# Half-row score products, the router folded into the value and output products, and a new order of one image step

### Which function is being tuned?

```python
h = _L0_tok_ref(x, ...)                                  # normalise, project to 192
h = concatenate([cls_tok, h], axis=1)                    # 197 tokens
# attention, on _layernorm(h)
qkv = x @ W_qkv + b_qkv                                  # 12 heads of 16
q = q * cos + rotate_every_two(q) * sin                  # k likewise
scores = einsum('bhqd,bhkd->bhqk', q, k) / sqrt(hd)
probs = softmax(scores, axis=-1)
h = h + (probs @ v) @ W_out + b_out
# router, on _layernorm(h)
probs = softmax(xf @ switch_w + switch_b, axis=-1)
prob_max, routes = max(probs), argmax(probs)
# capacity, two-layer expert with gelu, y * prob_max, and h + that
```

### What does the change do?

The keys are kept once. A product now reads only the 64 rows of its head: `scores_t` and `maxima` issue four products of 64 rows for a pair of heads, alternately on the upper and the lower 64 rows, into two banks. One step of either takes both banks, so there are 6 steps for an image where there were 12, and step u waits until step u-1 has been read whole. One `exps` and one `largest` read 788 elements where they read 394.

The logits no longer come from a transposition of the tokens after attention. The router's 8 columns are multiplied into the output weights ahead of the loop and stand beside the value weights, so they fall out of the output product and of the values' product (200 columns where there were 192); ScalarE scales the second part (`near`), VectorE adds both (`lga`), GpSimd scales the sum and adds the bias. PE's `turned` and `logits`, ScalarE's `turned` and VectorE's `logits` go. The copies of the second queries move from VectorE to ScalarE, those of the keys go whole to VectorE. The order of calls in a step changes on all four engines (PE and VectorE shown). Ahead of the loop the weights are loaded in another arrangement and the folding is computed.

```diff
 SCALE = 64.0
-NW = 3 * D
 NF = D + EXPERTS
+W_SW, W_V = 2 * D, 2 * D + EXPERTS
+NW = 3 * D + EXPERTS
 REST2 = REST + 2
...
+                def logits():
+                    if on_d:
+                        pool.wait_ge(S["lga"], d + 1)
+                        pool.wait_ge(S["ln2_rstd"], d + 1)
+                        carried(pool)
+                        pool.tensor_tensor(lgm[:, :, :], lga[:, :, :], rec[:, p, :, D + 1:D + 2].broadcast_to([P, 2, EXPERTS]), ALU.mult).then_inc(S["lgm"], 1)
+                        pool.wait_ge(S["lgm"], d + 1)
+                        wait(pool, S["route"], 12 * d - 10)
+                        carried(pool)
+                        pool.tensor_tensor(lgs[:, :, :], lgm[:, :, :], bsb[:, :].unsqueeze(1).broadcast_to([P, 2, EXPERTS]), ALU.add).then_inc(S["lgs"], 1)
+
...
+                        wait(pool, S["near"], 2 * (a - 1))
+                        carried(pool)
+                        pool.wait_ge(S["ln1_rstd"], a + 1)
+                        carried(pool)
+                        pool.tensor_tensor(std1[:, p, :], mve[:, 0, :], rstd1[:, :], ALU.mult).then_inc(S["ln1_std"], 1)
...
                 def exps(u):
                     if on_c:
-                        g, kt = u // 2, u % 2
-                        act.wait_ge(S["st_ps"], 12 * c + u + 1)
-                        wait(act, S["ctx_ps"], 3 * (c - 1) + g // 2 + 1)
-                        act.activation(pt[:, kt, 2 * g:2 * g + 2, :].rearrange("p c n -> p (c n)"), ps[:, 2 + u % 2, 0:2 * TOK],
-                                       ACT.Exp, scale=HD ** -0.5).then_inc(S["exp"], 1)
+                        act.wait_ge(S["st_ps"], 6 * c + u + 1)
+                        wait(act, S["ctx_ps"], 3 * (c - 1) + u // 2 + 1)
+                        act.activation(pt[:, :, 2 * u:2 * u + 2, :].rearrange("p k c n -> p c k n"),
+                                       ps[:, 2:4, 0:2 * TOK].rearrange("p c (k n) -> p c k n", k=2), ACT.Exp, scale=HD ** -0.5).then_inc(S["exp"], 1)
...
+                def queries2(u):
+                    if on_c:
+                        act.wait_ge(S["q2_ps"], 2 * c + u + 1)
+                        wait(act, S["st_ps"], 6 * c)
+                        act.activation(q2t[:, 3 * u:3 * u + 3, 0:TOK], half7[:, 0:3, 0:TOK], ACT.Copy).then_inc(S["q2_cp"], 1)
...
+                        both = ps[:, 4, 0:2 * (D + EXPERTS)].rearrange("p (t c) -> p t c", t=2)
+                        act.activation(va[:, p, :, :, 0:HD], both[:, :, EXPERTS:].rearrange("p t (h r) -> p t h r", r=HD), ACT.Copy).then_inc(S["v_cp"], 1)
+                        act.wait_ge(S["ln1_std"], m + 1)
+                        wait(act, S["lga"], m - 1)
+                        for t in range(2):
+                            act.activation(near[:, p, t, :], both[:, t, 0:EXPERTS], ACT.Copy, scale=std1[:, p, t:t + 1]).then_inc(S["near"], 1)
...
                 def scores_t(u):
                     if on_c:
-                        g, kt = u // 2, u % 2
-                        pe.wait_ge(S["q2_cp"], 2 * c + (1 if g < 3 else 2))
-                        wait(pe, S["exp"], 12 * c + u - 1)
-                        for i in range(2):
-                            last = pe.matmul(ps[:, 2 + u % 2, i * TOK:(i + 1) * TOK], kms[:, 1 - p, g, i, kt * P:(kt + 1) * P],
-                                             q2t[:, g, 0:TOK], start=True, stop=True)
+                        pe.wait_ge(S["q2_cp"], 2 * c + (1 if u < 3 else 2))
+                        wait(pe, S["exp"], 6 * c + u)
+                        for kt in range(2):
+                            for i in range(2):
+                                r = slice(64 * i, 64 * i + 64)
+                                last = pe.matmul(ps[:, 2 + i, kt * TOK:(kt + 1) * TOK], kms[r, 1 - p, u, kt * P:(kt + 1) * P], q2t[r, u, 0:TOK],
+                                                 start=True, stop=True)
                         last.then_inc(S["st_ps"], 1)
...
-                            o = ps[:, 5, t * D:(t + 1) * D]
-                            pe.matmul(o, t2[:, 0, t * P:(t + 1) * P], wf32[:, 0, 0:D], start=True, stop=False)
-                            last = pe.matmul(o, t2[0:65, 1, t * P:(t + 1) * P], wf32[0:65, 1, 0:D], start=False, stop=True)
+                            o = ps[:, 5, t * NF:(t + 1) * NF]
+                            pe.matmul(o, t2[:, 0, t * P:(t + 1) * P], wf32[:, 0, :], start=True, stop=False)
+                            last = pe.matmul(o, t2[0:65, 1, t * P:(t + 1) * P], wf32[0:65, 1, :], start=False, stop=True)
...
-                            last = stacked(ps[:, 4, t * D:(t + 1) * D], p, t, 2 * D, D)
+                            last = stacked(ps[:, 4, t * NF:(t + 1) * NF], p, t, W_SW, NF)
...
                 def maxima(u):
                     if on_m:
-                        q, g = u // 6, u % 6
                         pe.wait_ge(S["q_cp"], 2 * m + (1 if u < 3 else 2))
-                        wait(pe, S["s_max"], 12 * m + u - 1)
-                        pe.matmul(ps[:, u % 2, 0:2 * TOK], qt[:, g, q * P:(q + 1) * P], kms[:, p, g, :, 0:TOK], start=True, stop=True).then_inc(S["s_ps"], 1)
+                        wait(pe, S["s_max"], 6 * m + u)
+                        for q in range(2):
+                            for i in range(2):
+                                r = slice(64 * i, 64 * i + 64)
+                                last = pe.matmul(ps[:, i, q * TOK:(q + 1) * TOK], qt[r, u, q * P:(q + 1) * P], kms[r, p, u, 0:TOK], start=True, stop=True)
...
                 keys(0)
                 scores_t(0)
                 queries2(1)
+                keys(1)
+                project(0)
                 scores_t(1)
-                project(0)
+                queries(0)
                 scores_t(2)
-                keys(1)
+                weighted(0)
+                maxima(0)
                 scores_t(3)
-                turned()
+                queries(1)
+                project(1)
+                maxima(1)
                 scores_t(4)
+                weighted(1)
                 scores_t(5)
-                weighted(0)
-                queries(0)
-                scores_t(6)
-                project(1)
-                queries(1)
-                scores_t(7)
-                maxima(0)
-                maxima(1)
-                scores_t(8)
+                maxima(2)
                 arrive()
-                scores_t(9)
-                maxima(2)
-                weighted(1)
+                weighted(2)
                 maxima(3)
-                scores_t(10)
-                scores_t(11)
+                embed(0)
+                context(0)
                 maxima(4)
-                embed(0)
+                embed(1)
+                context(1)
                 maxima(5)
-                weighted(2)
-                maxima(6)
-                logits()
-                maxima(7)
-                context(0)
-                embed(1)
-                maxima(8)
-                maxima(9)
-                context(1)
                 embed(2)
-                maxima(10)
                 context_turned()
-                maxima(11)
                 embed(3)
                 squares()
...
-                        dve.tensor_copy(dst[:, 3 * u:3 * u + 3, 0:TOK], (half7 if second else half6)[:, 0:3, 0:TOK]).then_inc(S[sem + "_cp"], 1)
+                def queries(u):
+                    if on_m:
+                        dve.wait_ge(S["q_ps"], 2 * m + u + 1)
+                        wait(dve, S["s_ps"], 6 * m)
+                        dve.tensor_copy(qt[:, 3 * u:3 * u + 3, 0:TOK], half6[:, 0:3, 0:TOK]).then_inc(S["q_cp"], 1)
 
                 def keys(u):
                     if on_m:
                         dve.wait_ge(S["k_ps"], 2 * m + u + 1)
-                        wait(dve, S["st_ps"], 12 * (m - 1))
-                        dve.tensor_copy(kms[64:P, p, 3 * u:3 * u + 3, 1, 0:TOK], half6[64:P, 0:3, 0:TOK]).then_inc(S["k_cpd"], 1)
+                        wait(dve, S["st_ps"], 6 * (m - 1))
+                        dve.tensor_copy(kms[:, p, 3 * u:3 * u + 3, 0:TOK], half6[:, 0:3, 0:TOK]).then_inc(S["k_cpd"], 1)
 
                 def largest(u):
                     if on_m:
-                        q, g = u // 6, u % 6
                         if u == 0:
                             wait(dve, S["m_lo"], m)
-                        dve.wait_ge(S["s_ps"], 12 * m + u + 1)
-                        dve.tensor_reduce(mx[:, q, 2 * g:2 * g + 2], ps[:, u % 2, 0:2 * TOK].rearrange("p (b n) -> p b n", b=2), AX.X, ALU.max).then_inc(S["s_max"], 1)
+                        dve.wait_ge(S["s_ps"], 6 * m + u + 1)
+                        dve.tensor_reduce(mx[:, :, 2 * u:2 * u + 2].rearrange("p q i -> p i q"), ps[:, 0:2, 0:2 * TOK].rearrange("p i (q n) -> p i q n", q=2),
+                                          AX.X, ALU.max).then_inc(S["s_max"], 1)
...
-                def logits():
-                    if on_d:
-                        dve.wait_ge(S["lg_ps"], d + 1)
```

(154 more changed lines are left out.)

50 lines of the change are left out of this document (11 added, 39 removed).

### What does the profiler show before the change?

The page is one execution under the profiler, slowest core; times in us unless marked ns, Lnnn a source line. Parts: engine busy times, 40 slices in busy tenths (PEclk is TensorE's granted clock), DMA queues, the critical chain, the costliest instruction groups (busy, mean ns, idle before and its releaser), DMA issues.

```text
span 2032.6 us, 67165 instructions
## 1 busy us (share of the span) xinstructions
PE 1788.2 (88%) x19494; PEld 1462.2 (72%) x19495; DVE 1610.4 (79%) x4636; ACT 1284.5 (63%) x2724; POOL 1332.5 (66%) x2244
## 2 busy tenths in 40 slices
PE   2479999999999999999999999998711399999998
PEld 2458787878787777778787878776411299988997
DVE  4578999999999999999999999997338666665664
ACT  0157777676767676777777676765222277766765
POOL 4356767676767677676767676763258467776775
PEclk9779999999999999999999999998555599999999
DMA  6022222231222222222222121210044111111110
GB/s 139 22 55 55 66 50 70 48 72 48 69 50 65 55 61 59 57 63 54 65 50 69 48 72 48 69 35 25 10 136 126 48 49 55 56 51 50 52 54 25
DMA packets 129558, 119.51 MB, mean 59 GB/s; under 512 B 11180, under 2 KB 123087, under 8 KB 129365
## 3 DMA queue, kind: packets, MB, share of 16 engines
q1 hardware_dynamic: 117102, 97.36, 20.2%
q0 software_dynamic: 12384, 21.21, 3.0%
HBM read 87.40 MB, written 35.59 MB: 61 GB/s over the span
## 4 chain that ended last, share of the span: by engine, by line
PE 83%; issue 6%; DVE 5%; DMA 2%; POOL 1%; ACT 1%; SPq 1%; POOLq 0%; DVEq 0%; ACTq 0%
PE ps L626 13%; PE ps L1401 9%; PE ps L1417 8%; PE ps L602 8%; PE ps L668 7%; PE ps L734 7%; PE ps L653 7%; PE ps L609 6%; PE ps L693 2%; PE ps L694 2%; PE ps L678 2%; PE ps L775 2%; PE ps L755 2%; PE ps L774 1%; DMA gb<-in_gr_dram 1%
## 5 line engine op out<-in xcount | busy, mean ns | idle before, releaser
L971 DVE TENSOR_REDUCE mx<-ps 128x2 f32<-128x394 f32 x768 | 410.4, 554 | 28.2 <-PE ps L734 27.9
L484 ACT ACTIVATE pt<-ps 128x394 f32<-128x394 f32 x768 | 356.1, 494 | 75.0 <-PE ps L653 69.0
L626 PE MATMUL ps<-wfs,xs 121*128 121x193 f16 x3072 | 307.3, 251 | 14.1 <-DVE xs L925 12.2
L385 POOL TENSOR_TENSOR qks<-qk,qks 128x192 f16<-128x192 f32 x256 | 154.3, 623 | 225.8 <-ACT qks L510 225.8
L626 PEld LDWEIGHTS ps<-wfs,xs 121*128 121x128 f16 x3072 | 271.9, 99 | 25.5 <-issue 14.6
L653 PE MATMUL ps<-q2t,kms 128*128 128x197 f16 x1536 | 247.5, 249 | 9.0 <-ACT pt L484 2.2
L734 PE MATMUL ps<-kms,qt 128*128 128x394 f16 x768 | 237.8, 337 | 4.9 <-DVE mx L971 4.8
L1526 DVE TENSOR_TENSOR hl<-hf,hh 128x512 f16<-128x512 f32 x171 | 119.0, 696 | 154.3 <-ACT hh L1323 154.3
L1401 PE MATMUL ps<-xt,w1s 128*128 128x256 f16 x1710 | 200.6, 276 | 1.8 <-issue 1.8
L602 PE MATMUL ps<-wst,t 128*128 128x384 f16 (+1 forms) x1280 | 190.9, 288 | 5.0 <-DVE rb L977 4.9
L1294 POOL DMA_INDIRECT out_dram<-orow,xr x114 | 146.7, 1287 | 65.1 <-issue 51.6
(11 more groups left out here) (245 smaller groups left out, 4554.5 us busy)
## 6 DMA issues: line engine op xcount, KB each, us to landing
xb<-in_xt_dram SPq DMA_DIRECT2D x64, 741.1 KB
xr<-records SPq DMA_DIRECT2D x57, 196.0 KB, 2.5
hp<-hx SPq DMA_DIRECT2D x64, 96.0 KB
hr<-hp SPq DMA_DIRECT2D x64, 96.0 KB
f<-in_L_ffn_w_dram SPq DMA_DIRECT2D x8, 576.0 KB
wr<-in_wr_dram SPq DMA_DIRECT2D x1, 3630.0 KB
hp<-hx SPq DMA_DIRECT2D x64, 51.0 KB
hr<-hp SPq DMA_DIRECT2D x64, 51.0 KB
```

The source lines that it names most:

```text
L385: pool.tensor_tensor(qks[:, 1 - p, t, HEADS * w:HEADS * (w + 1), 1 + w, :], src[:, w, :, :], hi[:, w, :, :], ALU.subtract).then_inc(S["qk_ ...
L484: act.activation(pt[:, kt, 2 * g:2 * g + 2, :].rearrange("p c n -> p (c n)"), ps[:, 2 + u % 2, 0:2 * TOK], ACT.Exp, scale=HD ** -0.5).then ...
L626: last = pe.matmul(ps[:, 6, t * 256:t * 256 + D + 1], xs[:, a, k, t * P:(t + 1) * P], wfs[:, w, k, :], start=(k == 0 and j == 0), stop=(k ...
L971: dve.tensor_reduce(mx[:, q, 2 * g:2 * g + 2], ps[:, u % 2, 0:2 * TOK].rearrange("p (b n) -> p b n", b=2), AX.X, ALU.max).then_inc(S["s_ma ...
```

### What were the times without the change?

| | |
|---|---|
| median of 3 runs | 2033.29 us (2027.78 to 2035.71) |
| the profiled execution | 2034.42 us, span 2032.6 us |
| busy share of the span | PE 88%, VectorE 79%, GpSimd 66%, ScalarE 63% |
| mean granted TensorE clock | 0.935 |

### What happened to the run time?

The kernel now needs 3.5% less time.

The changed kernel takes 1959.41 us (median of 4 runs, 1957.25 to 1959.67) where the kernel before takes 2030.53 us beside it: a ratio of 0.9648, 95% interval 0.9618 to 0.9679. It is 71 us faster. The forecast was 1885 us, 147 us faster, in a range of 1825 to 1960 us: the measured time lies at its very edge, with about half of the gain.

The account below looks back on a forecast made before the run. The prediction took VectorE to bound the images' stage: 17.0 us of work plus about 1.2 us of stalls, 18.2 us a step, 2.3 less; over 64 images 147 us off 2033, about 1885 us, range 1825 to 1960.

Parts of the forecast that it names:

- The price of the score products: Images' stage, PE: the two score products take 7.5 us an image; if upper and lower rows overlap, up to 3.7 goes.
- PE loses 1.4 us for the logits: Images' stage, PE: the logits' products, 1.4 us for each image, go, and the transpositions before them, given no size.
- PE then needs 15 to 16 us: Images' stage: PE's need for an image after the change if the products overlap; about 18.5 us without the overlap.
- VectorE becomes the limit: Images' stage, likelier case: VectorE, left with 17.0 us of work an image after about 18.8, bounds the step.
- About 1.2 us of stalls: Images' stage: added to each step because no engine order is free of waits and score banks no longer alternate.
- The other side: Twelve hand-overs a step each make PE and reader wait about 0.4 us: 1.3 us slower, about 2115 us; slower: chance 0.07.
- The sum: Images' stage: VectorE's 17.0 us plus about 1.2 us of stalls give 18.2 us a step, 2.3 us less.

### Why was the prediction wrong: the direction held, the size did not?

The main cause of the outcome: the two products of a pair of heads, on the upper and the lower 64 rows, run on TensorE (PE) at once, and the gain hangs on that; but the overlap freed 1.76 us of a step and not the 3.7 us forecast, and new waits took 2.1 us back. A step is one turn of the images' loop, 20.60 us before and 19.49 us after. With both products put on the same rows, all else as changed and the meeting of VectorE and GpSimd described below kept out, the kernel took 2040.33 us, 1.0028 times the kernel before (interval 1.0009 to 1.0046), with an images' stage of 1302.7 us where the kernel before has 1294.9; with the overlap it took 1959.41 us, the stage 1231.9 us. Without the overlap nothing of the gain is left: what the router's removal frees is paid back in new waits. The router's removal and the new order of calls were not run by themselves; their shares below are read from the spacing of PE's matmuls.

Point by point:

- **The price of the score products: 7.5 us of PE's time for an image, of which up to half, 3.7 us, may go.** This is the step that failed. The 7.5 us were the busy times of the lines of `scores_t` (653) and `maxima` (734), 161.5 and 153.1 us over 42 images. A busy time counts each matmul to its end (248 and 333 ns), while the next one starts after 85 or 167 ns. In the chain of waits of the kernel before, over exactly one step, these lines hold 11.7% and 11.3% of 20.66 us, 4.75 us:

```profile
by line: PE ps L626 19.6%; PE ps L602 12.4%; PE ps L653 11.7%; PE ps L668 11.7%; PE ps L734 11.3%; PE ps L609 8.9%; PE ps L693 3.7%; PE ps L678 3.2%; PE ps L694 3.2%; PE ps L775 3.0%; PE ps L755 2.5%; PE ps L774 2.1%; PE ps L634 1.9%; PE ps
```

  From start to start they held 5.05 us with their waits, and after the change 3.29 us: 1.76 us gone, not 3.7. The overlap itself is nearly whole: by the starts in the trace two products on different rows follow each other by 3 to 4 ns, the next two by 92 ns. But a set of four, the products of a pair of heads, takes 0.275 us and not 0.17 to 0.18. Nine of the 12 sets are followed by products on all rows, and then 177 ns pass behind the last two instead of 82: about as much more as a weight load takes (94 ns), 0.9 us a step. Two sets that stand directly ahead of another lose as much to waits: with the exponentials cut to half their elements they took 0.18 us. The Trainium skill says in "Perfetto Trace Analysis", section "Identifying the Most-Contended Engine", that matmul busy time is no good measure of how close TensorE is to its limit, and points to the busy share of the weight loads: by these rows it fell from 78.99 to 67.64 us of 100. In "TensorEngine Tiling (Array Packing)", section "Key Properties", it says that a change of the tiling mode drains TensorE. The 95 ns at each change agree with that, though no run here tells a drain from a weight load that merely could not start earlier.
- **PE loses 1.4 us for the logits, and the transpositions before them.** 1.48 us went for both, but that the number fits is luck: the 1.4 us were the busy time of the logits alone, which held 1.17 us from start to start. The transpositions, which had no price, held 0.37 us, and the wider output product took 0.05 us more.
- **PE then needs 15 to 16 us, and VectorE becomes the limit with 17.0 us of work.** VectorE's work was right: 87.89% of a step of 19.49 us is 17.1 us. The limit was not. With 0.4 us taken off each of VectorE's six maxima, the kernel gained 11 us (1948.66 us). PE's order needed about 17.4 us: 20.60 less 1.76 and 1.48.
- **About 1.2 us of stalls, since the score banks are no longer used in turn.** This term had no working, and it was 2.1 us, on PE. Three waits for exponentials hold most of it: about 0.75, 0.27 and 0.45 us from start to start. That the missing second bank makes them, and not the new order of calls, is argued and was not run. With the exponentials cut to half their elements the kernel took 1919.39 us, 40 us less, and then waited for VectorE's maxima. The rest is other short waits and the weight loads where products on all rows are followed by half-row ones.
- **The other side: each of the twelve hand-overs costs 0.4 us, and the kernel is slower, at 2115 us.** The mechanism was there, in 3 hand-overs of 12; the other nine cost under 0.2 us each, most of them with other work in between.
- **The sum, 17.0 us of VectorE's work and 1.2 us of stalls, 18.2 us a step.** Measured: 17.4 us of PE's order and 2.1 us of waits and open loads, 19.5 us. Of the 1.3 us that the forecast missed, 0.4 come from the limit and 0.9 from the stalls. Told as a gain: 1.76 + 1.48 - 2.13 = 1.11 us (2.13: 2.01 us that the transpositions and the weighted values hold more though they do no other work, and 0.12 of the rest), where 2.3 us were forecast.

That PE's order sets the step is shown less cleanly than the rest. With a third of the embedding's products left out, 1.35 us a step, and the two engines kept apart, the images' stage was shorter by 48 us (1231.9 to 1184.1), 0.5 us a step in the steady part; the rest came back as waits for ScalarE and VectorE. The whole kernel got only 7 us faster by it (1952.5 us), since the experts' stage, untouched, took 42 us longer: PE paused in it five times while instructions were being loaded. So it is VectorE that is ruled out as the limit; PE's order with its waits for ScalarE fits best, and no single engine's work could be cut for its full price any more.

### What carries over to other kernels?

Price a TensorE saving from the spacing of the matmuls' starts (the chain of waits over one period gives it), never from a line's busy total, which counts the overlap of one matmul with the next. Half-row products on different rows do overlap, but each change between half-row and full-row products cost about 95 ns here, so put such sets next to each other as far as their hand-overs allow; and a bank taken away from a hand-over may come back as a wait where the order has too little work between. Before trusting a run that takes work away, compare the lengths of operations and stages that the edit doesn't touch, and the granted clock in them.

### What did the runs show of the hardware that was not expected?

A VectorE operation with two inputs in SBUF (tokens and their high part, 128x192) takes 0.41 us, and 1.84 us when GpSimd's subtraction of 121x784 elements starts just ahead of it: it ends 0.2 us behind GpSimd's. The Trainium skill tells of it in "SBUF — State Buffer", section "Who interferes with whom": a VectorE instruction with two SBUF inputs contends with a GpSimd instruction that reads SBUF, over ports that are locked exclusively, and the order of issue decides which of the two blocks. Both runs in which they met agree (both products on the same rows, and a third of the embedding's products left out), and in both runs with GpSimd held back the operation was at 0.41 us again. In the kernel after, the two pass each other: VectorE's pair ends at 816.1 us and GpSimd's subtraction starts at 816.16 us. Keeping the two apart was worth 97 us with the embedding cut (2049.3 to 1952.5) and 108 us with both products on the same rows (2147.84 to 2040.33).

Not all of that is waiting. In the run with the embedding cut and the two engines meeting, PE waited 1.14 us and the 16 weighted products behind that wait took 1.40 us, where they take 0.88 us elsewhere in the same run (timeline of PE):

```profile
615.00 1.40 PE L690 MATMUL ps<-pt,va 128*32 128x197 f32 x16
...
636.67 0.88 PE L690 MATMUL ps<-pt,va 128*32 128x197 f32 x16
```

The granted clock of 600 to 700 us was 0.95 there and 1.00 in the kernel after: from 615.2 to 618.6 us, behind that wait, it was at the lower of its two levels, 1.2 GHz. After the like wait of the next step, ahead of 636 us, it did not fall. In the images' stage from 165 us on it was at the lower level 26 times, 99 us in all, in this run and 23 times, 130 us, in the run with both products on the same rows; in the kernel after and in both runs with GpSimd held back, not once. In two such stretches of 3.4 us of the run on the same rows 21 and 20 products ran, where at the higher level 40 us had 441, about 37 for the same time. By that, as an estimate, some 60 of the 108 us and 40 of the 97 us came by the clock, and the rest by the waits themselves.
